# Decoder block on one core: PSUM banks regrouped, constants queued behind the weights, new instruction lists, and unread products in TensorE's waits

## The edit

1. PSUM: SC holds the self scores, PR all projections of S, TR the fp16 transposes, PV the transposes of the probabilities, their products with v and the output projection. The natural scores of K move from X3 to X0 and X1 (for the last sequence to A), two heads a step; those of C's last sequence and its feed-forward products use the four banks of A. F moves from X2 to X3.
2. The q, k, v bias is no product of TensorE after the first sequence: it is rotated once (`W0.bias`, `W0.turn`) and GpSimd adds it in `s_add`; the v bias is added by VectorE. The weights of the heads are multiplied into the weights by GpSimd (`w_scale_w`) and not into rotary tables.
3. The projections of K are three fp16 products instead of fp32 ones, with high and low parts made by ScalarE and GpSimd. `c_share` is fp16.
4. Masks, cross weights and late constants are loaded behind the weights, on the sync queue.
5. `warm` steps at the start and the end write products that nobody reads.
6. All four lists are new; the branch without hidden positions comes first.

```diff
-        QB = (A[0], A[1], A[3])
-
-        def k_banks(b):
-
-            return A if b == B - 1 else [X3]
+        SC, PR, TR, PV = A
+
+        def natural(b, h):
+
+            return (X0, X1)[h % 2] if b < B - 1 else A[h % 4]
+
+        def turned(b, h):
+
+            return (X0, X1)[h % 2] if b < B - 1 else A[h % 4]
+
+        def gate_bank(b, n):
+
+            return X3 if b < B - 1 else A[n]
+
+        def before(b, n):
+
+            return max(0, n - (2 if b < B - 1 else 4))
...
+            def w_warm(b, n):
+
+                for _ in range(n):
+                    mm(X0 if b else X2, ident16, k16[:, 0:512], start=True, stop=True)
...
             def s_qkv(b, n):
 
-                if n == 0:
-                    wait(pe, "xnTl", b, 1)
-                elif n == 1:
-                    wait(pe, "x1", b, 0)
...
+                wait(pe, "rope_mul", b, 2 * n) if n else wait(pe, "xnTl", b, 1)
                 if b == 0:
                     pe.wait_ge(w_lo, n + 1)
+                by_rows = b == 0 and n < NCH - 1
                 parts = [(k, a, w) for k in range(KD) for a, w in ((0, 0), (0, 1), (1, 0))]
                 for k, a, w in parts:
-                    mm(QB[n % 3], xnT[:, a, k, :], wqkv[:, w, n, k, :], start=((k, a, w) == parts[0]), stop=False)
-                if b == 0 and n == 0:
-                    pe.wait_ge(brows_set, 5)
-                at = C16["bias"][0] + n * P
-                mm(QB[n % 3], k16[:, at:at + P], brow[:], start=False, stop=True).then_inc(sg["qkv_ps"], 1)
+                    last = mm(PR, xnT[:, a, k, :], wqkv[:, w, n, k, :], start=((k, a, w) == parts[0]), stop=((k, a, w) == parts[-1] and not by_rows))
+                if by_rows:
+                    pe.wait_ge(brows_set, 6)
+                    last = spread_bias(PR, n, False)
+                last.then_inc(sg["qkv_ps"], 1)
...
+            def products(dst, left, right):
+
+                for m, (l, r) in enumerate(((0, 0), (0, 1), (1, 0))):
+                    last = mm(dst, left(l), right(r), start=(m == 0), stop=(m == 2))
+                return last
...
-                    last = mm(k_banks(b)[0][:, m * T:(m + 1) * T], xw_sb[:, 2 + m, :], ctx_sb[:], start=True, stop=True)
+                    last = products(X3[:, m * T:(m + 1) * T], lambda w: xwhl[:, w, 2 + m, :], lambda w: chl[:, w, :])
...
+                wait(pe, "xmax", b, before(b, 2 * p + 2))
+                for h in (2 * p, 2 * p + 1):
+                    for m in range(TB):
+                        dst = natural(b, h)[:, m * T:(m + 1) * T]
+                        last = mm(dst, qst[strip(h), h // XJ, m * P:(m + 1) * P], kst[strip(h), b % 2, h // XJ, :], start=True, stop=not hidden["any"])
...
-                        last = mm(X2[:, n * P:(n + 1) * P], k32[0:32, at + n * P:at + (n + 1) * P], xri[:], start=True, stop=True)
+                    last = mm(X2[:, n * P:(n + 1) * P], k16[0:64, at + n * P:at + (n + 1) * P], xri[:], start=True, stop=True)
...
-                else:
+                    if b == B - 1:
+                        wait(pe, "xexp", b, XH)
+                elif b < B - 1:
                     wait(pe, "fhid", b, n)
...
             def s_add(b, r):
 
                 wait(pool, "rope_mul", b, 2 * r + 2)
+                if b:
+                    if b == 1:
+                        pool.wait_ge(b_rot, r + 1)
+                    g_.tensor_tensor(rot_b[:, r % 2, :], rot_b[:, r % 2, :], rb[:, r, :], ALU.add).then_inc(sg["biased"], 1)
+                    wait(pool, "biased", b - 1, r + 1)
                 g_.tensor_tensor(rot[:, r % 2, :], rot[:, r % 2, :], rot_b[:, r % 2, :], ALU.add).then_inc(sg["roped"], 1)
...
+            def w_scale_w(_, n):
+
+                pool.wait_ge(kw_set, 1)
+                pool.wait_ge(d_w[n], 16)
+                w = stage[:, n, :].rearrange("p (k h d) -> p k h d", k=KD, d=HD)
+                by = kws[:, 8 * (n - 1):8 * n].rearrange("p (o h u) -> p o h u", o=1, u=1).to_broadcast([P, KD, 8, HD])
+                g_.tensor_tensor(w, w, by, ALU.mult).then_inc(w_kw, 1)
```

More of the change, by code:

```diff
@@ L40 @@
 _at = 0
-for _n, _w in (("ident", P), ("causal", P), ("cos", HD), ("sin", HD), ("xk_cos", T), ("xk_sin", T),
-               ("xq_cos", T), ("xq_sin", T), ("kcol", 1), ("selc", XA * TB * 32), ("selb", XA * TB * P)):
+for _n, _w in (("ident", P), ("causal", P), ("cos", HD), ("sin", HD), ("bscale", 1), ("xk_cos", T), ("xk_sin", T),
+               ("xq_cos", T), ("xq_sin", T), ("kcol", 1), ("selc", XA * TB * 64)):
     C32[_n] = (_at, _at + _w)
@@ L49 @@
 _at = P + NCH * P
-for _n, _w in (("ten", P), ("kmax", 2 * P), ("k_hi", XG * P), ("k_lo", XG * P), ("q_hi", XG * P), ("q_lo", XG * P)):
+for _n, _w in (("ten", P), ("kmax", 2 * P), ("k_hi", XG * P), ("k_lo", XG * P), ("q_hi", XG * P), ("q_lo", XG * P), ("selb", XA * TB * P)):
     C16[_n] = (_at, _at + _w)
@@ L80 @@
[L80 to L84, removed]
@@ L397, in run, with tables, factors @@
                     of[name](b, n)
-        def tables(r):
-            if r == 0:
-                return (c(n).rearrange("p (o d) -> p o d", o=1).to_broadcast([P, 8, HD]) for n in ("cos", "sin"))
-            return cq[:, 8 * (r - 1):8 * r, :], sq[:, 8 * (r - 1):8 * r, :]
-        def factors(r, src, dst, dst_b):
-            cos, sin = tables(r)
+        def tables():
+            return (c(n).rearrange("p (o d) -> p o d", o=1).to_broadcast([P, 8, HD]) for n in ("cos", "sin"))
+        def factors(src, dst, dst_b):
+            cos, sin = tables()
             halves = [t.rearrange("p (h t d) -> p h t d", t=2, d=HD // 2) for t in (src, dst_b)]
@@ L424, in _ @@
                 sp.dma_start(stage[:, n, :], w_qkv[:, n, :]).then_inc(d_w[n], 16)
+            sp.dma_start(rowb[:, R_BV:], rows[:, R_BV:].to_broadcast([P, 512])).then_inc(d_row2, 16)
+            sp.dma_start(maskn, mask_n).then_inc(d_mask, 16)
+            sp.dma_start(maskt, mask_t).then_inc(d_mask, 16)
+            sp.dma_start(xw_f, xw).then_inc(d_x, 16)
             sp.wait_ge(sg["xn1"], 1)
@@ L472, in w_totals, with spread_bias, w_bias @@
                 mm(X3[:, 0:4], ones[:], small[:, 0:4], start=True, stop=True).then_inc(totals, 1)
+            def spread_bias(dst, n, start=True):
+                at = C16["bias"][0] + n * P
+                return mm(dst, k16[:, at:at + P], brow[:], start=start, stop=True)
+            def w_bias(_, r):
+                pe.wait_ge(brows_set, 6)
+                if r >= 2:
+                    pe.wait_ge(b_mul, 2 * (r - 1))
+                spread_bias((X0, X1)[r % 2], r).then_inc(b_ps, 1)
+            def w_warm(b, n):
+                for _ in range(n):
+                    mm(X0 if b else X2, ident16, k16[:, 0:512], start=True, stop=True)
@@ L513, in s_transpose @@
                     src = [qs[:, n % 2, h] for h in range(8)]
-                wait(pe, "qkT", b, n) if n else wait(pe, "pT", b, 0)
-                dst = A[2].bitcast(F16)
+                wait(pe, "qkT", b, n)
+                dst = TR.bitcast(F16)
                 for m, a in enumerate(src):
@@ L522, in s_scores @@
                 wait(pe, "qkT", b, 3 + g // 2)
-                if g >= 2:
-                    wait(pe, "masked", b, 4 * (g - 1))
-                else:
-                    wait(pe, "rope_mul", b, 6 + 2 * g)
+                wait(pe, "masked", b, GRP * g)
                 for j in range(GRP):
                     for v in range(2):
-                        last = mm(A[g % 2][:, j * P:(j + 1) * P], qT[:, GRP * g + j, :], kT[:, g, v, :],
+                        last = mm(SC[:, j * P:(j + 1) * P], qT[:, GRP * g + j, :], kT[:, g, v, :],
                                   start=(v == 0), stop=(v == 1))
@@ L534, in s_transpose_p @@
                 wait(pe, "normed", b, g + 1)
-                wait(pe, "pT", b, g) if g else wait(pe, "qkT", b, 6)
+                if g % 2:
+                    wait(pe, "pT", b, g)
+                else:
+                    wait(pe, "oTl", b, g // 2) if g else wait(pe, "x1", b, 0)
                 for j in range(GRP):
-                    last = nc.tensor.transpose(A[2][:, j * P:(j + 1) * P], ex[:, g % 2, j, :], ident)
+                    last = nc.tensor.transpose(PV[:, j * P:(j + 1) * P], ex[:, g % 2, j, :], ident)
                 last.then_inc(sg["pT_ps"], 1)
@@ L543, in s_pv @@
                     wait(pe, "v_sb", b, 1)
-                    wait(pe, "rope_mul", b, 10)
-                else:
-                    wait(pe, "oTl", b, n)
                 wait(pe, "pT", b, 2 * n + 2)
@@ L549, in s_pv @@
                     g = 2 * n + e
-                    last = mm(A[3][HD * e:HD * e + HD, :], v_sb[:, g * HD:(g + 1) * HD], pT[:, g % 4, :], start=True, stop=True)
+                    last = mm(PV[HD * e:HD * e + HD, :], v_sb[:, g * HD:(g + 1) * HD], pT[:, g % 4, :], start=True, stop=True)
                 last.then_inc(sg["pv"], 1)
@@ L555, in s_wo @@
                 if n == 0:
-                    wait(pe, "masked", b, NH)
-                wait(pe, "oTl", b, n + 1)
```

(115 more changed lines are left out.)

547 lines of the change are left out of this document (280 added, 267 removed).

## What the kernel has to compute

```python
def reference(x, ctx, mask, Wq, bq, ..., W_up, W_gate, W_down):
    x = x + self_attention(layernorm(x), Wq, bq, Wk, bk, Wv, bv, Wo, bo, key_weights)
    x = x + cross_attention(layernorm(x), ctx, mask, wq, bq, wk, bk, wv, bv, wo, bo)
    return x + ternary_ffn(layernorm(x), W_up, W_gate, W_down)
# self:  q, k, v = x @ W.T + b; q, k = rope(q), rope(k)
#        scores = q . k * HEAD_DIM**-0.5 * key_weights; causal; softmax; @ v; @ Wo.T + bo
# cross: q = wq x + bq, k = wk c + bk, v = wv c + bv; rope on 4 of 8; scores / sqrt(8); mask; softmax; @ v; wo
# ffn:   w -> clip(round(w / mean|w|), -1, 1) * mean|w|; (silu(x up) * (x gate)) @ down
```

## Where the time went without the edit

| part | value |
|---|---|
| median of 3 runs | 563.76 us |
| TensorE (PE) busy | 475.5 us, 84% |
| VectorE (DVE) busy | 405.8 us, 72% |
| ScalarE (ACT) busy | 356.9 us, 63% |
| GpSimd (POOL) busy | 190.1 us, 34% |
| mean granted TensorE clock | 0.918 |
| HBM over the span | 26 GB/s |

### Profiler output for the unedited kernel

How to read it: one execution, slowest core, us unless ns; L and a number is a source line. 1 busy time by engine, 2 the same in 40 slices (tenths; PEclk the granted TensorE clock), 3 DMA queues, 4 the chain that set the end, 5 groups by cost and what they waited for, 6 DMA issues and landing times.

```text
span 563.5 us, 11708 instructions
## 1 busy us (share of the span) xinstructions
PE 475.5 (84%) x4146; PEld 297.3 (53%) x4146; DVE 405.8 (72%) x1259; ACT 356.9 (63%) x959; POOL 190.1 (34%) x184
## 2 busy tenths in 40 slices
PE   0755788689989999999899999998999998865655
PEld 0243455345546765676566656664666565444333
DVE  5897849367969877887788779877887688743032
ACT  3297546474697579756975697579758975441311
POOL 4292235332635054505451544154416330000000
PEclk9986799589999999999999999999999999975755
DMA  8850000000000000000000000000000000000000
GB/s 295 334 200 35 1 1 21 1 2 2 20 2 2 1 11 20 1 2 12 20 1 3 10 20 2 1 11 21 1 2 2 20 2 1 10 1 0 11 0 10
DMA packets 6684, 15.69 MB, mean 28 GB/s; under 512 B 864, under 2 KB 4448, under 8 KB 5984
## 3 DMA queue, kind: packets, MB, share of 16 engines
q1 hardware_dynamic: 5184, 11.73, 5.9%
q10 hardware_dynamic: 1440, 3.17, 1.5%
HBM read 13.85 MB, written 1.05 MB: 26 GB/s over the span
## 4 chain that ended last, share of the span: by engine, by line
PE 65%; issue 12%; DVE 10%; ACT 10%; DMA 1%; POOL 0%; SPq 0%; POOLq 0%; ACTq 0%; DVEq 0%
PE PS L500 10%; PE PS L562 8%; PE PS L550 5%; PE PS L728 5%; PE PS L537 5%; PE PS L633 5%; PE PS L529 4%; ACT ex L1092 4%; PE PS L517 3%; PE PS L677 3%; PE PS L736 3%; PE PS L659 2%; DVE xnm L890 2%; PE PS L612 2%; PE PS L504 2%
## 5 line engine op out<-in xcount | busy, mean ns | idle before, releaser
L890 DVE TENSOR_REDUCE xnm<-PS 128x2 f32<-128x512 f32 x128 | 86.5, 686 | 40.6 <-PE PS L633 39.5
L1197 POOL TENSOR_TENSOR ex<-ex,rinv 128x512 f32<-128x512 f32 x64 | 67.0, 1047 | 108.8 <-DVE rinv L828 108.4
L1092 ACT ACTIVATE ex<-sm,nmax 128x128 f32<-128x128 f32 x256 | 99.6, 397 | 0.0
L1126 ACT ACTIVATE ffw<-PS 128x512 f32<-128x512 f32 x128 | 71.0, 599 | 40.3 <-PE PS L659 30.8
L1184 POOL TENSOR_TENSOR rot<-rot,rot_b 128x512 f32<-128x512 f32 x40 | 54.3, 1359 | 69.4 <-DVE rot_b L804 68.9
L500 PE MATMUL PS<-wqkv,xnT 128*128 128x512 f16 x288 | 71.7, 386 | 1.3 <-DVE xnT L795 0.9
L822 DVE CUSTOM_DVE_ANT_0 sm<-PS,k 128x128 f32<-128x128 f32 x256 | 58.1, 283 | 4.2 <-PE PS L529 3.8
L633 PE MATMUL PS<-kst,qst 32*128 32x256 f16 x256 | 48.9, 281 | 11.6 <-DVE xnm L890 7.2
L1098 ACT COPY pT<-PS 128x512 f32<-128x512 f32 x64 | 37.5, 587 | 25.8 <-PE PS L537 25.5
L1092 ACT ACTIVATION_READ_ACCUMULATOR ex<-sm,nmax 128x1 f32 x256 | 49.8, 195 | 0.0
L562 PE MATMUL PS<-wo,oT 128*128 128x256 f16 x384 | 48.3, 277 | 1.5 <-DVE oT L841 0.9
(11 more groups left out here) (122 smaller groups left out, 834.5 us busy)
## 6 DMA issues: line engine op xcount, KB each, us to landing
ffw<-in_w_qkv SPq DMA_DIRECT2D x6, 512.0 KB, 10.8
ffw<-in_w_o SPq DMA_DIRECT2D x2, 1024.0 KB, 6.4
x_sb<-in_x SPq DMA_DIRECT2D x8, 128.0 KB, 2.3
ffw<-in_w_down SPq DMA_DIRECT2D x1, 1024.0 KB, 4.7
ffw<-in_w_up SPq DMA_DIRECT2D x1, 1024.0 KB, 6.4
ffw<-in_w_gate SPq DMA_DIRECT2D x1, 1024.0 KB, 4.9
ctx_sb<-in_ctx SPq DMA_DIRECT2D x8, 128.0 KB, 2.5
out<-wk SPq DMA_DIRECT2D x8, 128.0 KB, 1.7
```

What stands on the lines that cost most here:

```text
L890: v.tensor_reduce(xnm[:, h // XJ, h % XJ, :], banks[h % len(banks)].rearrange("p (m t) -> p m t", m=TB), AX.X, ALU.min).then_inc(sg["xmax" ...
L1092: a.activation(ex[:, g % 2, j, :], sm[:, g % 2, j, :], ACT.Exp, bias=nmax[:, h:h + 1], scale=-1.0, accum_out=ssum[:, h:h + 1]).then_inc(sg ...
L1126: a.activation(xpT[:, h % XBUF].rearrange("p m t -> p (m t)"), (X0, X1)[h % 2], ACT.Exp, scale=-1.0).then_inc(sg["xexp"], 1)
L1197: g_.tensor_tensor(ex[:, g % 2], ex[:, g % 2], r, ALU.mult).then_inc(sg["normed"], 1)
```

## Measured

New time over old: 0.8994, so faster.

The changed kernel takes 508.53 us (median; 508.3 to 509.41), the kernel before 563.69 us, 55 us less; the ratio is 0.8994, 95% interval 0.8963 to 0.9026. The forecast was 520 us, between 497 and 546. The profiled execution took 509.41 us with a span of 507.6 us.

A forecast was written before the change was run, and what follows sets the result against it. TensorE was taken to bound the middle, waits and a half clock the end. From 563.8 us it took 25 (middle), 15 (end) and 4 (start), giving 520 us, between 497 and 546.

The forecast's parts named there:

- 25 us off, since VectorE and ScalarE become the next bound: Middle: 25 us counted of TensorE's 30 to 40 us, since VectorE at 84% and ScalarE at 76% keep their work.
- The 30 to 40 us: Middle: work leaving TensorE altogether, from bias products, fp32 shares, fp32 projections of K and natural scores.
- perhaps 10: Middle: what most of the 48 bias products take in the chain, against 18.4 us busy.
- The shares and a third of the projections: Middle: about two thirds of the fp32 share products (9.8 us) and some third of three fp32 projections leave TensorE.
- GpSimd's additions harmless: Middle: GpSimd gets some 35 more additions, but is busy for only 39.12 of 100 us.
- 15 us off the last 83 us: End: four last feed-forward products no longer wait for each other's readers, and unread products hold the clock up; 15 us.
- perhaps 4 us, with weights ahead of constants and rotary tables gone: Start: loading weights before constants and dropping rotary tables gives perhaps 4 us.
- The way to be slower: Projections: longer rotations make one bank hold TensorE about 0.5 us each, lists stall; some 575 us; slower by over 1%: 0.07.

## Afterwards

### Why the prediction was right

The forecast said faster, 520 us, and 508.5 us was measured. Its mechanism held: TensorE bounds the middle and got less to do there, and the end was bound by waits and a low clock. The start was mis-sized, and so was the split of the middle, where the sum came out right partly by luck.

**The main cause.** TensorE finishes sooner, by four parts; three of them were put back, alone and together, and make up 33 of the 55 us.

- The granted clock, 14 us. With the unread products taken out the changed kernel took 523.3 us, and the clock fell from 0.98 to 0.78 in its first 80 us and from 0.92 to 0.78 after the sixth store. Put alone into the kernel of before they brought it from 565.1 us in the same comparison to 551.7 us. A granted clock of 0.78 in a stretch is a mixture of 1.2 and 2.4 GHz; one feed-forward product group took 1.89 us at the lower and 1.07 us at the higher level. The Trainium skill says, on the page "Trainium Architecture — The Big Picture", section "What this means for kernel authors", that this engine runs at 1.2 or 2.4 GHz depending on recent activity; the trace agrees, with these two times, the longer one behind idle times.
- Products taken off TensorE, 11 us. With the time of bias products, shares and projections put back the kernel took 519.6 us; with the bias products of five of the six projections alone 513.6 us.
- Four banks for the last feed-forward, 7 us. On one bank the kernel took 515.2 us, by three waits of 1.48 us and the lower clock behind them.
- All that is left, some 23 us: the other banks, the lists, and the head weights moved out of the rotary tables. With the three parts above undone at once the kernel took 543.6 us, 33 us of the 55; the remaining 23 us were not divided further. The stretches between the stores of outputs, in this kernel and in the one before, give 8.7 us of it to the start, 5.7 us to the middle and 8.9 us to the sequence between fifth and sixth store, the last two in part only work that the new lists moved into other stretches. One part of it is seen: the natural scores, two heads a step on two banks. A step of two heads takes 0.39 us on TensorE, as long as one head before, so the group was busy for 12.6 us in the middle instead of 25.1 us; with the pairs alone undone it was 26.2 us again. What this is worth in time against the old list was not measured, since undoing it in the new lists also brought waits (573.8 us).

**The middle: "25 us off, since VectorE and ScalarE become the next bound".** From the first to the sixth store it was 23.3 us (275.8 to 252.5 us), so the size was right, but not for the reason given. TensorE stayed the bound: busy for 204.4 of 214.7 us, VectorE for 181.2, and products put back cost nearly their full time. The 30 to 40 us that 25 was cut down from were too many to begin with. The bias was priced well, "perhaps 10" us: products put back cost 0.20 us each, so 48 are 9.6 us, where their group is busy for 18.4 us. The shares and a third of the projections were counted at their groups' busy times, some 14 us (two thirds of 9.8, a third of 9.4, 8.4 and 5.8 us); put back together with 24 bias products they made the middle 7.7 us longer, which leaves 2.9 us for four sequences, or some 6 us for eight (an estimate). Busy times of groups overlap: in the middle of the kernel before they sum to 261 us, and the engine was busy for 222.3 us. That one error offset the other is luck.

**GpSimd's additions harmless.** Right as far as shown: with them out and the bias products back the middle was 4.0 us longer, 0.20 us for each of 20 products, and such a product took 0.22 us in the chain of before.

**The end: 15 us off the last 83 us.** Measured 17.1 us after the sixth store, from 79.1 to 62.0 us, by the two causes named: without the unread products this stretch was 8.7 us longer, with the feed-forward on one bank 6.6 us. With both undone, and the taken-off products put back, it was 79.4 us.

**The start: "perhaps 4 us, with weights ahead of constants and rotary tables gone".** This is the step that failed: 15.6 us. The order of the loads brought nothing that is seen (first store at 193.6 us with the loads moved back, 193.0 us without). The step put the clock at nothing, which the trace of before had below full in the first 80 us (the number before the last two, 0.87):

```profile
0.00:80.00 80.00, 43.59 (x267) 26.43 (x267) 59.91 (x147) 46.33 (x106) 33.35 (x29) 0.87 0.41 152
```

Without the unread products the first store came at 199.2 us, 6.2 us later. Of the rest, 8.7 us stayed when the clock, the products and the four feed-forward banks were undone together, so they belong to what was left in, the other banks, the lists and the rotary tables; what the rotary tables alone gave was not tried.

**The way to be slower** that was named, stalls behind the one projection bank (575 us, a price not worked out from rows), showed little: TensorE waited 1.2 us for it from the first to the fifth store. Idle time of TensorE there did rise, from 5.8 to 10.3 us.

### What to carry to other kernels

Where a list in program order leaves the matmul engine waiting, read the granted clock by stretch first: at half clock the work behind the wait takes longer too, and products that nobody reads may be the cheapest remedy. They gave 14 us here, but put into the old list's start only 2.1 us, no more than that stretch scatters. Size work taken off the bounding engine by the time that it adds to a full stretch and not by the busy time of its group. And test the banks and the lists together: a list that was made for two banks lost 62 us on one, where all the other banks and lists together gave some 23 us.

### What was not expected of the hardware

A wait costs twice through the clock: three idle times of 1.48 us between four product groups put the last two of them from 1.07 to 1.89 us. Natural scores of different heads on different banks run side by side: one head took 0.39 us, two took 0.39 us and four 0.41 us. And four fp16 passes take nearly as long as an fp32 product: the shares took 4.3 us as 64 fp16 products and 4.4 us as the fp32 instructions before, in four sequences each. The Trainium skill's page "FP8 and Floating Point Precision", section "TensorE Precision Notes", gives four passes for true fp32; the trace agrees with these two numbers.
